# Attention: one table set for logarithm and exponential, the first pair normalised image by image, the first convolution in front of the loop

**Profile.** One profiled execution on the slowest core, in us unless ns is written; L12 is line 12 of the kernel. 1 busy time (PEld: TensorE's weight loads), 2 busy tenths in 40 slices (PEclk: granted clock), 3 DMA queues, 4 the chain that ended last, 5 costly groups with the idle time before them and its releaser, 6 DMA issues. The chain is left out here.

```text
span 1205.8 us, 20734 instructions
## 1 busy us (share of the span) xinstructions
PE 1034.9 (86%) x5905; PEld 893.0 (74%) x5905; DVE 628.5 (52%) x1686; ACT 528.2 (44%) x1333; POOL 266.8 (22%) x274
## 2 busy tenths in 40 slices
PE   6966679999999999962699999985575799989998
PEld 6955568888888888852466666664575799978997
DVE  5488653222222333225456665455758455546887
ACT  6037254444444444423354555330545566653433
POOL 0000012111111111117522000000000544525664
PEclk9999999999999999985799999975555899999999
DMA  9533501111111111126311100000630344434553
GB/s 356 228 122 123 175 27 49 54 56 54 54 53 53 53 53 53 45 102 181 92 53 53 36 1 1 1 35 1 183 131 1 111 140 138 139 114 130 156 151 107
DMA packets 65398, 110.44 MB, mean 92 GB/s; under 512 B 10068, under 2 KB 47590, under 8 KB 64295
## 3 DMA queue, kind: packets, MB, share of 16 engines
q1 hardware_dynamic: 52070, 73.46, 17.4%
q0 software_dynamic: 12960, 35.41, 10.5%
q10 hardware_dynamic: 288, 0.47, 0.1%
HBM read 73.90 MB, written 35.40 MB: 91 GB/s over the span
## 5 line engine op out<-in xcount | busy, mean ns | idle before, releaser
L580 POOL DMA_INDIRECT experts_rows_sb<-h_rows,ids_i x142 | 134.3, 946 | 762.6 <-POOLq L523 435.6
L767 DVE TENSOR_TENSOR experts_a_sb<-experts_a_sb,experts_bankU 128x512 f32<-128x512 f32 x71 | 48.9, 688 | 224.2 <-PE experts_bankU L179 224.2
L720 ACT ACTIVATE experts_a_sb<-experts_bankG 128x512 f32<-128x512 f32 (+1 forms) x142 | 69.7, 491 | 93.3 <-PE experts_bankG L179 91.9
L711 ACT ACTIVATE experts_hT<-experts_bankH 128x256 fp32r<-128x256 f32 x142 | 54.1, 381 | 89.7 <-PE experts_bankH L640 89.7
L733 ACT ACTIVATE experts_y_sb<-experts_bankY 128x256 f32<-128x256 f32 x142 | 54.5, 384 | 85.6 <-PE experts_bankY L176 66.8
L921 POOL DMA_INDIRECT attn_y<-y_rows,pos_i x64 | 65.1, 1018 | 103.5 <-DVE x_res L1263 50.3
L177 PE MATMUL attn_bankC<-attn_padded,attn_w_half 128*128 128x512 f32 x144 | 75.7, 526 | 6.9 <-ACT attn_feat L1156 4.6
L588 POOL DMA_INDIRECT shared_routed_sb<-y_rows,pos_i x64 | 67.2, 1050 | 62.4 <-DVE x_res L790 34.9
L176 PE MATMUL experts_bankY<-down_plain,experts_aT_plain 128*128 x284 | 72.9, 379 | 0.0
L331 PE MATMUL moe_bankT<-konst_sb,xn 128*128 128x128 f32 x128 | 34.8, 431 | 44.3 <-DVE xn L387 44.3
L182 DVE TENSOR_TENSOR experts_aT<-experts_bankA,experts_aT 128x256 fp32r<-128x256 f32 x142 | 59.6, 420 | 24.0 <-ACT experts_aT L728 24.0
(11 more groups left out here) (348 smaller groups left out, 2958.8 us busy)
## 6 DMA issues: line engine op xcount, KB each, us to landing
y_rows<-experts_y_sb SPq DMA_DIRECT2D x142, 128.0 KB
h_rows<-xn SPq DMA_DIRECT2D x32, 256.0 KB, 3.7
x_res<-in_x SPq DMA_DIRECT2D x4, 1024.0 KB, 12.0
mix_xT<-in_xt SPq DMA_DIRECT2D x4, 1024.0 KB, 13.9
gate_raw<-in_L_ffn_gate_w SPq DMA_DIRECT2D x1, 4096.0 KB, 13.8
up_raw<-in_L_ffn_up_w SPq DMA_DIRECT2D x1, 4096.0 KB, 23.2
x_rows<-x_res SPq DMA_DIRECT2D x16, 256.0 KB, 2.4
x_res<-x_rows SPq DMA_DIRECT2D x8, 512.0 KB, 3.8
```

Of the source, the lines that this page charges most:

```text
L580: nc.gpsimd.indirect_dma_start(rows[t % DEPTH][:, :], None, h_dram, bass.IndirectOffsetOnAxis(ap=ids_i[:, t:t + 1], axis=0)).then_inc(s_ro ...
L720: nc.scalar.activation(a_sb[i % RING][:, :], bankG[i % RING][:, 0:hidden], ACT.Silu if gate is not None else ACT.Relu).then_inc(s["act"], 1)
L767: nc.vector.tensor_tensor(a_sb[i % RING][:, :], a_sb[i % RING][:, :], bankU[i % RING][:, 0:hidden], ALU.mult).then_inc(s["a"], 1)
```

**Starting point.**

| what | value |
|---|---|
| time, median of three runs | 1213.06 us (1211.38 to 1213.83) |
| the profiled execution, own time | 1207.68 us |
| its span | 1205.8 us |
| mean granted clock of TensorE in it | 0.919 of full speed |
| TensorE busy over the span | 1034.9 us (86%) |
| VectorE, ScalarE busy | 628.5 us (52%), 528.2 us (44%) |
| attention part | from about 535 us to about 840 us |
| TensorE busy, granted clock, 542 to 557 us | 0.00 of 15 us, 0.50 |
| the same, 557 to 570 us | 8.36 of 13 us, 0.55 |
| the same, 570 to 592 us | 11.81 of 22 us, 0.77 |
| the same, 592 to 620 us | 23.94 of 28 us, 0.94 |
| the same, 704 to 732 us | 27.20 of 28 us, 1.00 |

**Reference program.**

```python
# before it: x = x + (the two routed expert rows of each token, weighted)
xn = (x - mean) / sqrt(var + eps)                 # per token, 256 channels
y  = relu(conv3x3(xn, entry_w) * entry_s + entry_b)   # 256 -> 128 channels
qv, qh, feat = (relu((y @ w) * s + b) for w, s, b in (vqk, hqk, val))
A_v = softmax(einsum('niwg,njwg->nwij', qv, qv))
A_h = softmax(einsum('nhig,nhjg->nhij', qh, qh))
s_v = einsum('nwij,njwc->niwc', A_v, feat);  x_v = s_v * gate(s_v summed over a row)
s_h = einsum('nhij,nhjc->nhic', A_h, x_v);   x_h = s_h * gate(s_h summed over a column)
x  += concat(relu((x_h @ end_w) * end_s + end_b), relu(mean(xn) @ il_w ...))
```

**Change tried.** Ahead of its first work in the attention part, ScalarE loads a table set that holds both the logarithm and the exponential, in place of a small warm-up logarithm. For pair 0 the gathers come in the order of the images, and statistics, root, deviations and normalise are done for two tiles, then for the other two. On VectorE the steps of splitting the weights come between those parts. TensorE runs the first convolution in front of the loop: 12 steps, the turn of the first image of pair 1, six steps, and then the turn of its second image, which before came after step 12.

```diff
--- before.py
+++ after.py
@@ -863,7 +863,6 @@
             ones2 = sb("attn_ones2", [2, P], HALF, on=on)
             branch_sb = sb("attn_branch", [IMAGES, F], on=on)
             branches = sb("attn_branches", [P, IMAGES * F], on=on)
-            warm = sb("attn_warm", [P, 4], on=on)
             bankC, bankT, bankQ, bankF, bankX, bankG = (pb(f"attn_bank{n}", 512, on=on) for n in "CTQFXG")
             bankS = {ax: pb(f"attn_bankS_{ax}", 512, on=on) for ax in AXES}
             bankP = {"down": bankQ, "along": bankF}
@@ -875,6 +874,21 @@
 
             def has(p):
                 return 0 <= p < PAIRS
+
+            WHOLE = range(PT)
+            FIRST, SECOND = range(HALVES), range(HALVES, PT)
+
+            def order(p):
+
+                if p == 0:
+                    return [(k, t) for half in (FIRST, SECOND) for k in range(2) for t in half]
+                return [(k, t) for k in range(2) for t in WHOLE]
+
+            def place(p, k, t):
+                return p * 2 * PT + order(p).index((k, t))
+
+            def batch(p, tiles):
+                return 0 if (p, tiles) == (0, FIRST) else p + 1
 
             def w_part(n):
                 return slice(n * STEPS * F // W_PARTS, (n + 1) * STEPS * F // W_PARTS)
@@ pool: the order of the gathers
                 for p in range(PAIRS):
-                    for k in range(2):
-                        for t in range(PT):
-                            u, j = (p * 2 + k) * PT + t, p * PT + t
+                    for k, t in order(p):
+                        u, j = place(p, k, t), p * PT + t
...
@@ -928,7 +941,7 @@
                 def turn(p, n):
                     if not has(p):
                         return
-                    pe.wait_ge(s["xn"], p + 1)
+                    pe.wait_ge(s["xn"], batch(p, WHOLE if p else (FIRST, SECOND)[n]) + 1)
                     if p * 2 + n:
                         pe.wait_ge(s["lows"], p * 2 + n)
                     for kc in range(KC):
@@ -1072,7 +1085,13 @@
                         last = nc.tensor.matmul(bankE[:, t * P:(t + 1) * P], gated2[:, t * P:(t + 1) * P], end_w[:, :], start=False, stop=(t == 3))
                     last.then_inc(s["out"], 1)
 
-                for i in range(-1, PAIRS + DRAIN):
+                turn(0, 0)
+                turn(0, 1)
+                convolve(0, 0, 12)
+                turn(1, 0)
+                convolve(0, 12, STEPS)
+                turn(1, 1)
+                for i in range(1, PAIRS + DRAIN):
                     if i == 1:
                         pe.wait_ge(loads["attn"], ATTN_LOADS * 16)
                         pe.wait_ge(s["mask"], 1)
@@ -1118,24 +1137,25 @@
             @block.scalar
             def _(act):
 
-                def normalise(p):
-                    if not has(p):
-                        return
-                    act.wait_ge(s["rstd"], p + 1)
+                def normalise(p, tiles=WHOLE):
+                    if not has(p):
+                        return
+                    act.wait_ge(s["rstd"], batch(p, tiles) + 1)
                     if p:
                         act.wait_ge(s["turned"], p * 2)
-                    for t in range(PT):
+                    for t in tiles:
                         last = nc.scalar.activation(xn_p[:, t * C:(t + 1) * C], x_tile(p * PT + t), ACT.Identity,
                                                     bias=m_bias[:, t:t + 1], scale=m_scale[:, t:t + 1])
                     last.then_inc(s["xn"], 1)
 
-                def root(p):
-                    if not has(p):
-                        return
-                    act.wait_ge(s["var"], p + 1)
-                    nc.scalar.activation(m_log[:, :], m_var[:, :], ACT.Ln).then_inc(s["log"], 1)
-                    act.wait_ge(s["log"], p + 1)
-                    nc.scalar.activation(m_rstd[:, :], m_log[:, :], ACT.Exp, scale=-0.5).then_inc(s["root"], 1)
+                def root(p, tiles=WHOLE):
+                    if not has(p):
+                        return
+                    cols = slice(tiles[0], tiles[-1] + 1)
+                    act.wait_ge(s["var"], batch(p, tiles) + 1)
+                    nc.scalar.activation(m_log[:, cols], m_var[:, cols], ACT.Ln).then_inc(s["log"], 1)
+                    act.wait_ge(s["log"], batch(p, tiles) + 1)
+                    nc.scalar.activation(m_rstd[:, cols], m_log[:, cols], ACT.Exp, scale=-0.5).then_inc(s["root"], 1)
 
                 def high(p, n):
                     if not has(p):
@@ -1223,12 +1243,18 @@
                         act.wait_ge(s["gated2"], p)
                     nc.scalar.activation(feat2[:, :], bankX[:, :], ACT.Copy).then_inc(s["feat2"], 1)
 
+                nc.scalar.preload_act_table_set("natural_log_exp_and_others")
                 act.wait_ge(loads["conv"], 16)
                 for n in range(W_PARTS):
                     nc.scalar.activation(w_half[0][:, w_part(n)], w_raw[:, w_part(n)], ACT.Copy).then_inc(s["w_high"], 1)
-                nc.scalar.activation(warm[:, :], K("ones")[:, 0:4], ACT.Ln)
                 act.wait_ge(s["border"], 1)
-                for i in range(-2, PAIRS + DRAIN):
+                for n, half in enumerate((FIRST, SECOND)):
+                    root(0, half)
+                    normalise(0, half)
+                    high(0, n)
+                root(1)
+                normalise(1)
+                for i in range(0, PAIRS + DRAIN):
                     if i == 1:
                         act.wait_ge(loads["attn"], ATTN_LOADS * 16)
                     relu(i - 1)
@@ -1256,40 +1282,43 @@
                     if k == 0:
                         dve.wait_ge(s_x[p], 16)
                     for t in tiles:
-                        j, u = p * PT + t, (p * 2 + k) * PT + t
+                        j, u = p * PT + t, place(p, k, t)
                         dve.wait_ge(s_in[u % Y_RING], (u // Y_RING + 1) * 16)
                         if k == 1:
-                            dve.wait_ge(s["sum"], p * 2 * PT + t + 1)
+                            dve.wait_ge(s["sum"], place(p, 0, t) + 1)
                         nc.vector.scalar_tensor_tensor(out=x_tile(j), in0=y_in[u % Y_RING][:, :], scalar=w_top[:, j + k * TILES:j + k * TILES + 1],
                                                        in1=x_tile(j), op0=ALU.mult, op1=ALU.add).then_inc(s["sum"], 1)
 
-                def statistics(p):
+                def statistics(p, tiles=WHOLE):
                     if not has(p):
                         return
-                    dve.wait_ge(s["sum"], (p + 1) * 2 * PT)
-                    for t in range(PT):
+                    cols = slice(tiles[0], tiles[-1] + 1)
+                    dve.wait_ge(s["sum"], place(p, 1, tiles[-1]) + 1)
+                    for t in tiles:
...
-                def deviations(p):
+                def deviations(p, tiles=WHOLE):
                     if not has(p):
                         return
+                    cols = slice(tiles[0], tiles[-1] + 1)
                     if p:
-                        dve.wait_ge(s["xn"], p)
-                    dve.wait_ge(s["root"], p + 1)
+                        dve.wait_ge(s["xn"], p + 1)
+                    dve.wait_ge(s["root"], batch(p, tiles) + 1)
...
                 sums_p = pooled[:, :].rearrange("p (k n) -> p k n", k=KC)
 
@@ -1431,16 +1460,24 @@
                     nc.vector.memset(by_row[:, :, 1:ROWS + 1, 0:1], 0.0)
                     last = nc.vector.memset(by_row[:, :, 1:ROWS + 1, W2 - 1:W2], 0.0)
                 last.then_inc(s["border"], 1)
-                add_routed(0, 0, range(PT))
-                for t in range(PT):
-                    low_weights(t)
-                    add_routed(0, 1, range(t, t + 1))
-                statistics(0)
-                deviations(0)
+                for k in range(2):
+                    add_routed(0, k, FIRST)
+                statistics(0, FIRST)
+                low_weights(0)
+                add_routed(0, 0, SECOND[0:1])
+                deviations(0, FIRST)
+                add_routed(0, 0, SECOND[1:2])
+                low_weights(1)
+                low_weights(2)
+                add_routed(0, 1, SECOND[0:1])
+                low_weights(3)
+                add_routed(0, 1, SECOND[1:2])
+                statistics(0, SECOND)
                 lows(0, 0)
+                deviations(0, SECOND)
+                add_routed(1, 0, WHOLE)
                 lows(0, 1)
-                for k in range(2):
-                    add_routed(1, k, range(PT))
+                add_routed(1, 1, WHOLE)
                 statistics(1)
                 deviations(1)
                 tables()
```

More of the change, by code:

```diff
@@ L915, in _ @@
                 for p in range(PAIRS):
-                    for k in range(2):
-                        for t in range(PT):
-                            u, j = (p * 2 + k) * PT + t, p * PT + t
[L919 to L923, removed]
+                    for k, t in order(p):
+                        u, j = place(p, k, t), p * PT + t
```

(25 more changed lines are left out.)

**Predicted.** The prediction took TensorE's waiting at the start of the attention part as the bound: 11.5 us gained at the second convolution plus about 2.5 us from table loads, together 14 us, giving 1199 us, range 1194 to 1206 us.

**Outcome.** The kernel needs nearly the same time, 0.36% less.

| | before | after |
|---|---|---|
| time, median of six runs each, same chip | 1211.48 us (1209.51 to 1213.83) | 1206.22 us (1205.1 to 1207.01) |
| ratio, 95% interval | | 0.9964 (0.995 to 0.9978) |
| profiled execution, own time; span | 1207.68; 1205.8 us | 1205.52; 1203.6 us |
| mean granted clock of TensorE | 0.919 | 0.917 |

The change is faster by 5.3 us. The forecast was 14 us, and the time lies 0.2 us above the top of its range. The profiled execution of the kernel before was a quick one, 3.8 us under the median, so that the two spans differ by 2.2 us alone. First the busy times of the page of after, then TensorE's timeline, the rows that answer to the earlier trace rows: start, duration, instruction, [idle before <- what ended it].

A forecast was written before the change was run, and what follows sets the result against it.

The forecast's parts named there:

- First convolution 4.4 us earlier, at 559.4 us: Attention start: normalising pair 0 by image and losing a 1.28 us table load bring TensorE's first convolution forward about 4.4 us.
- Its matmuls then run on and end near 576 us: First convolution on TensorE: 54 matmuls no longer wait behind pair 1; 18 take 6.8 us, 36 with one turn about 9.8.
- Pair 1's deviations: VectorE, before pair 1's normalise: ended at 577.4 us, would come some 8 to 11 us earlier, leaving up to 1.5 us waiting.
- 11.5 us expected at the second convolution: TensorE's second convolution was to start at about 585 us (583 to 588) instead of 596.5, gaining 11.5 us.
- The chain behind the first convolution: Pair 1's second turn, high, lows, deviations, normalisation and relu in a row: about 7 us before the second convolution, not 3.2.
- Twelve table loads fewer for six pairs, 2.5 us on the path: ScalarE, attention part: six pairs lose two 1.28 us loads each; about 2.5 us in all lies on TensorE's path.
- The strongest other side: VectorE's pauses around 574 us enter the first convolution's chain, loads repeat per pair, second convolution no earlier than 600: 1217 us; slower 0.03.

**Why the prediction was right in its start and its table loads, and wrong in pair 1.**

**What set the time.** The kernel became 5.3 us faster (1211.48 to 1206.22) because ScalarE no longer reloads its table between logarithm and exponential: the table set alone, put into the kernel before, gave 1205.53 against 1211.0 us, as much as the whole change. The new order of the first pair and of the first convolution, which should have been the larger part, was held back by late starts on VectorE, operations that began 1 to 2.5 us after the one that they wait for had ended, while GpSimd issued 32 indirect gathers without a break. With the gathers cut into runs of 16, 8, 12 and then fours and nothing else changed, the changed kernel took 1194.18 us (ratio to the kernel before 0.9857, 0.9821 to 0.9892, with that kernel at 1210.54 us beside it), 12.0 us less than without.

**First convolution 4.4 us earlier, at 559.4 us:** right. It started at 559.56 (563.84 before); counted from the start of the attention part it came 5.2 us earlier.

**Its matmuls then run on and end near 576 us; the second convolution follows after about 7 us of chain and up to 1.5 us of waiting, at about 585:** the durations were right (as given they add up to 583 to 584.5 us), the moment was not. In the changed kernel TensorE stopped for 8.63 us at the turn (the transposition) of pair 1's first image, and the second convolution started at 594.55. The stop also cost clock, which the forecast had taken as full: behind it the granted clock was 0.50, the level of 1.2 GHz, from 580.1 to 584.0 us, and 1.00 from 584.4 us on. Of the last eighteen matmuls the first nine started 0.43 us apart and the rest 0.26 us, about 1.5 us more for the nine. With the gathers in shorter runs that turn waited for nothing, the second turn came at 575.65 and the second convolution at 584.09, near where the forecast had it.

**Pair 1's deviations (VectorE's five last operations before the images are normalised) 8 to 11 us earlier, with up to 1.5 us of waiting left:** this is the step that failed. Their last operation started at 576.51 instead of 577.35 us, 0.8 us earlier. The forecast moved a chain of small VectorE operations to an earlier time and took the pauses between them for something that stayed behind at about 574 us; in the changed kernel they reached further forward, to 562 us, and the chain met them there: between 562 and 577 us six pauses of 1.2 to 2.5 us on VectorE, before operations of 0.2 to 0.4 us, and one of 1.2 us on ScalarE, before the root. With shorter runs of gathers the same operation started at 565.32 us, 12.0 us earlier than in the kernel before. So of the 11.5 us expected at the second convolution 2.0 arrived (2.8 counted from the start of the attention part).

Not all of the 11.5 us was the change's own. With each pair's gathers held until the pair before was added, in both kernels, no operation of pair 1 started late in either, and the change moved the second convolution from 590.42 to 583.85 us, by 6.6 us. The rest was time that the kernel before lost to the same late starts (with its gathers held so, its own second convolution came 6.1 us earlier, at 590.42 instead of 596.50): the forecast counted on leaving them behind, and only another order of the gathers did that.

**The chain behind the first convolution costs about 7 us instead of 3.2:** right. TensorE waited 7.49 us for the relu of the first convolution (3.23 before).

**Twelve table loads fewer for six pairs, 2.5 us on the path:** right, and larger in its share than thought. Five periods, from the relu of one convolution to that of the next, became 2.8 us shorter in all (2.5 us with the table set alone), and the first relu gained as well: with the table set alone it came 1.6 us nearer to the start of the part. The kernel before loaded a table of 1.28 us sixteen times in the attention part, the changed one once. The Trainium skill, "ScalarE: Activation LUTs", section "Table sets: the hidden batching unit", names natural_log_exp_and_others as a set that holds both functions; the trace agrees, sixteen loads to one. That page of the Trainium skill puts a load at about 2.7 us; here one takes 1.283 us, and the measurement decides.

**The strongest other side, pauses that move into the chain behind the first convolution, 1217 us:** the late starts did hold the chain back, but earlier than there, in pair 1's statistics and deviations. It was the right danger at the wrong place, and it was priced as rare: it had a chance of a few in a hundred, though the pauses stood in the trace of the kernel before, in small operations that had no reason to wait.

**How sure the cause is.** That the late starts hang on the order of the gathers is shown by moving and by cutting them. Held back until 566 us, the gathers formed a run of 28 up to 601 us, and ScalarE started 11 us late at 606.52 us; spread out only for two pairs, they formed a run of 24 up to 606 us, with late starts between 598 and 611 us; cut into runs of at most 16, they left none in pair 1's chain. That it is not the ten small parameter loads was shown by packing them into two (1208.84 us; the late starts stayed). It is not the number of gathers in the stretch either, nor the load on the DMA engines: between 562 and 582 us twelve gathers started with the late starts and without them, and the DMA engines were busy for 37% and 42% of the time.

What it is in the order stays open. An unbroken run of a certain length is not the whole condition: with bursts of eight in every pair one operation of VectorE still started 2.1 to 3.6 us late in three of the later pairs, while a run of twelve, 577 to 591 us, left none there in the fastest kernel. How the gathers delay other engines stays open as well. No run changed the bytes of the gathers and kept their number. For every timed execution a span and a granted clock were recorded, and whether that recording has a part in the late starts no run shows. And the moments told here are those of one execution of each kernel.

**What to carry to other kernels.**

Where a chain of small operations shows pauses of a microsecond and more that no producer explains, look at what else runs in that stretch before moving the chain: pauses that belong to the stretch will wait for it at the new place too. Before a reordering is priced, ask whether its gain has to pass through such a stretch, and if so, price it at both ends. A prefetch that is as deep as its ring allows can cost more than it hides; here shorter runs of gathers, with the ring unchanged, took the changed kernel from 1206.22 to 1194.18 us, while holding each pair's gathers until the pair before was added left it at 1214.26 us, as late starts came back behind the bursts of eight in the later pairs. So a new order of the gathers has to be looked at over the whole part, and not only where the late starts were first seen.

**What the runs showed of the hardware.**

- Indirect gathers in a row on GpSimd, 1.25 us each, go with late starts on other engines. In runs of 24 to 32 they came from the fourteenth to the twenty-fifth gather on, and still behind the last (in the changed kernel up to 581.46 us, 4.2 us after it): 1.2 to 2.5 us before small operations of VectorE there, and in the kernel with the gathers held back an operation of ScalarE that began at 606.52 us, about 11 us after the matmul that it waits for had ended (595.3 us). Bursts of eight in the later pairs brought 2.1 to 3.6 us before one operation of VectorE.
- It is not only engines that wait for another: with the small tables packed into two, TensorE's matmuls inside a convolution, with nothing to wait for, paused for up to 2.38 us.
- The Trainium skill, "VectorE: DVE Perf Modes", section "The DRAIN you can't avoid", measured eight copies as taking the same time with a semaphore after each as with one after the last, and says that "the semaphore costs nothing extra here". For the small operations of this kernel the trace differs, and the measurement decides: with the gathers in short runs, operations of 0.16 us that wait for the semaphore of the one before start 0.20 us apart (564.35, 564.55, 564.75), those of the same size without such a wait 0.07 to 0.08 us apart (563.28, 563.36, 563.43). Within the long run the waiting ones start 1.40 to 1.56 us apart (571.45, 573.01, 574.41).
